# Four 13-bit pieces for the list by source, one-hots made four columns at a time, and 167 of 391 columns scattered by GpSimd

**Trace summary.** The page is one execution under the profiler, slowest core; times in us unless marked ns, Lnnn a source line. Parts: engine busy times, 40 slices in busy tenths (PEclk is TensorE's granted clock), DMA queues, the critical chain, the costliest instruction groups (busy, mean ns, idle before and its releaser), DMA issues. The chain is left out here.

```text
span 6499.0 us, 108814 instructions
## 1 busy us (share of the span) xinstructions
PE 4718.4 (73%) x21790; PEld 3703.7 (57%) x21791; DVE 3611.8 (56%) x12643; ACT 2538.9 (39%) x8675; POOL 3699.6 (57%) x3788
## 2 busy tenths in 40 slices
PE   3976664886788788576777888868655565556997
PEld 1544443675666666465555788867533354335876
DVE  7998887326555555647887444452455445544112
ACT  0975551115998899424554311112200010002222
POOL 4107771574775777374776477754277757771221
PEclk8989996997888788698999655559877777777998
DMA  2013332223344344333333111122233323342445
GB/s 53 3 33 102 103 102 64 79 55 115 106 106 92 101 106 106 72 110 120 104 104 84 27 8 8 8 19 78 93 105 105 105 65 105 105 100 84 176 170 175
DMA packets 300058, 562.04 MB, mean 86 GB/s; under 512 B 84760, under 2 KB 178626, under 8 KB 299586
## 3 DMA queue, kind: packets, MB, share of 16 engines
q0 software_dynamic: 167008, 401.55, 24.6%
q1 hardware_dynamic: 119852, 146.38, 6.9%
q10 hardware_dynamic: 13110, 13.08, 0.6%
HBM read 491.05 MB, written 69.70 MB: 86 GB/s over the span
## 5 line engine op out<-in xcount | busy, mean ns | idle before, releaser
L1080 PE MATMUL psM<-G,S 128*128 128x257 f32 (+3 forms) x6080 | 1939.2, 456 | 984.0 <-DMA G<-table_ones,ids 596.5
L1080 PEld LDWEIGHTS psM<-G,S 128*128 128x128 f32 x6080 | 1329.9, 251 | 1408.3 <-DVE acc L1111 620.5
L1111 DVE TENSOR_TENSOR acc<-acc,psM 128x257 f32 (+3 forms) x3068 | 1152.5, 376 | 1010.2 <-PE psM L1080 841.2
L1005 POOL DMA_INDIRECT G<-table_ones,ids x1248 | 1195.0, 958 | 757.9 <-ACT ids L952 402.4
L1005 POOL DMA_INDIRECT G<-table_gat,ids x840 | 809.6, 964 | 266.2 <-issue 252.4
L963 ACT ACTIVATE G<-G 128x64 f32<-128x64 f32 x3360 | 824.7, 333 | 6.8
L1005 POOL DMA_INDIRECT G<-table_ffn_gat,ids x548 | 521.3, 951 | 175.0 <-issue 144.7
L1579 DVE TENSOR_TENSOR ys<-psY,b2b 128x256 f32<-128x256 f32 x248 | 105.3, 425 | 801.2 <-PE psY L1518 746.7
L1459 POOL DMA_INDIRECT out_by_choice<-ys,to_choice x248 | 247.5, 998 | 526.3 <-DVE ys L1579 471.1
L1032 PEld LDWEIGHTS psE<-AD,St 128*128 128x128 f32 x2800 | 510.8, 263 | 27.8 <-issue 6.6
L1005 POOL DMA_INDIRECT G<-table_gcn,ids x416 | 400.5, 963 | 194.0 <-issue 125.8
(11 more groups left out here) (381 smaller groups left out, 7106.9 us busy)
## 6 DMA issues: line engine op xcount, KB each, us to landing
w1s<-in_L_ffn_W SPq DMA_DIRECT2D x32, 1024.0 KB, 8.9
w2s<-in_L_ffn_W SPq DMA_DIRECT2D x32, 1024.0 KB, 5.9
G<-table_ones,ids POOLq DMA_INDIRECT x1248, 2.8
land<-out_by_choice SPq DMA_DIRECT2D x75, 256.0 KB, 3.1
G<-table_gat,ids POOLq DMA_INDIRECT x840
rows_by_token<-XN SPq DMA_DIRECT2D x20, 640.0 KB, 3.3
G<-table_ffn_gat,ids POOLq DMA_INDIRECT x548, 2.4
G<-table_gcn,ids POOLq DMA_INDIRECT x416
```

The costliest lines, as they stand in the source:

```text
L1005: pool.indirect_dma_start(G[:, g, j, :], None, table, bass.IndirectOffsetOnAxis(ids[:, g, j:j + 1], 0)).then_inc(gathered[g], 16)
L1080: nc.tensor.matmul(psM[:, j, 0:W], S[:, g, j, :], G[:, g, j, :], start=True, stop=True).then_inc(summed, 1)
L1111: nc.vector.tensor_tensor(ab, ab, psM[:, n0 % EG, 0:W], ALU.add).then_inc(added, 1)
```

**Starting point.**

| | us |
|---|---|
| median of 3 runs | 6503.13 |
| the profiled execution | 6501.18 |
| its span, first to last instruction | 6499.0 |
| sorts on VectorE, start of the slot loop | 146.3 |
| end of the slot loop | 429.5 |
| first instruction of the next block | 438.5 |

**Reference program.**

```
edge_index = jnp.stack([src, dst])
x = x + _L0_gnn_ref(_layernorm(x, axis=-1), edge_weight, src, dst)
x = x + _L0_ffn_ref(...)   # mixture of experts, top 2 of 8
x = x + _L1_gnn_ref(...)   # attention over the edges, twice
...
def _L0_gnn_ref(x, values, row, col):
    msgs = values[:, None] * x[col]
    return jax.ops.segment_sum(msgs, row, num_segments=N_NODES)
```

**Change tried.**

`by_pool` of the list by source goes from 75 to 167, so the loop has 224 columns. The key and the weight are cut into four pieces of 13 bits (three of them from key and weight alone, `parts[1]` from both). Each piece is put at the top of the mantissa and the low exponent bits of an f32 whose other exponent bits are set (`UPPER`), so that it is exact in f16; `quarter_payload` builds the four, `join_quarters` takes them out of the sums. `split_payload` ends early for this list, and the pieces and the records' key are made ahead of `place_edges`. In the loop a step is now a group of four columns with a ring of two groups: VectorE makes `Pp` of four columns in one tensor_tensor, waits for it, makes two of the four pieces of the four columns in another tensor_tensor, and then four `Ot`; ScalarE makes the other two pieces with eight copies; TensorE runs 16 products into four banks. `Ot` lies in the room of the scan.

```diff
-    LA = Edges("by_src", 50000, 75, 2, False)
+    LA = Edges("by_src", 50000, 167, 2, False)
...
+            if e is LA:
+                return
...
+        def quarter_payload(link, v, ewi, parts):
+            p = [parts[:, :, k] for k in range(4)]
+            link(nc.vector.tensor_scalar(p[3], ewi, FIELD, UPPER, ALU.bitwise_and, ALU.bitwise_or))
+            link(nc.vector.tensor_scalar(p[2], ewi, 13, FIELD, ALU.logical_shift_left, ALU.bitwise_and))
+            link(nc.vector.tensor_scalar(p[2], p[2], UPPER, None, ALU.bitwise_or))
+            link(nc.vector.tensor_scalar(p[0], v["tk"][:, :], 13, FIELD, ALU.logical_shift_left, ALU.bitwise_and))
+            link(nc.vector.tensor_scalar(p[0], p[0], UPPER, None, ALU.bitwise_or))
+            link(nc.vector.tensor_scalar(p[1], v["tk"][:, :], KEY_TOP, UPPER, ALU.bitwise_and, ALU.bitwise_or))
+            link(nc.vector.tensor_scalar(v["ti"][:, :], ewi, 6, WT_TOP, ALU.logical_shift_right, ALU.bitwise_and))
+            link(nc.vector.tensor_tensor(p[1], p[1], v["ti"][:, :], ALU.bitwise_or))
+
+        def join_quarters(link, e, room, bits, got, there):
...
-                RING = 4
-                Pp = sb("Pp", [P, RING, P], F16)
-                Pk = sb("Pk", [P, RING, 5, P], F16)
-                Ot = sb("Ot", [P, RING, LA.tiles], F16)
-                psV = pb("psV", [P, 5, 512])
+                FOUR = 4
+                Pp = sb("Pp", [P, 2, FOUR, P], F16)
+                Pk = sb("Pk", [P, 2, FOUR, 4, P], F16)
+                Ot = ranked["scan"].rearrange("p t c -> p (t c)")[:, 0:2 * FOUR * LA.tiles].rearrange("p (r j t) -> p r j t", r=2, j=FOUR)
+                psV = pb("psV", [P, 4, 512])
...
+                            if e is LA:
+                                link(nc.vector.tensor_copy(rec[:, :, 0], v["tk"][:, 0:BYP]))
+                                quarter_payload(link, v, ewi, parts)
+                                dve.sem_inc(split, 1)
...
-                                link(nc.vector.scalar_tensor_tensor(out=rec[:, :, 0], in0=la["high"][:, 0:BYP], scalar=1024.0,
-                                                                    in1=la["low"][:, 0:BYP], op0=ALU.mult, op1=ALU.add))
...
-                        def place(n, r):
-
-                            nc.vector.tensor_scalar(Pp[:, r, :], iota16[:, 0:P], la["pos"][:, col(n)], None, ALU.is_equal).then_inc(placed_p, 1)
-                            nc.vector.tensor_scalar(Pk[:, r, 0, :], iota16[:, 0:P], la["pos"][:, col(n)], la["high"][:, col(n)], ALU.is_equal, ALU.mult)
-                            nc.vector.tensor_scalar(Pk[:, r, 1, :], iota16[:, 0:P], la["pos"][:, col(n)], la["low"][:, col(n)], ALU.is_equal, ALU.mult)
-                            nc.vector.tensor_scalar(Ot[:, r, :], iota16[:, 0:LA.tiles], la["tile"][:, col(n)], None, ALU.is_equal).then_inc(placed_t, 1)
...
+                        def place(i, r):
+
+                            n = r * FOUR if i is None else i * (2 * FOUR) + (2 * FOUR + r * FOUR)
+                            pos = la["pos"][:, col(n, FOUR)].unsqueeze(2).to_broadcast([P, FOUR, P])
+                            nc.vector.tensor_tensor(Pp[:, r, :, :], iota16[:, 0:P].unsqueeze(1).to_broadcast([P, FOUR, P]), pos, ALU.is_equal).then_inc(placed_p, 1)
+                            dve.wait_ge(placed_p, r + 1 if i is None else i * 2 + (r + 3))
+                            nc.vector.tensor_tensor(Pk[:, r, :, 0:2, :], Pp[:, r, :, :].unsqueeze(2).to_broadcast([P, FOUR, 2, P]),
+                                                    part_f[:, col(n, FOUR), 0:2].unsqueeze(3).to_broadcast([P, FOUR, 2, P]), ALU.mult)
+                            for j in range(FOUR):
+                                m = nc.vector.tensor_scalar(Ot[:, r, j, :], iota16[:, 0:LA.tiles], la["tile"][:, col(n + j)], None, ALU.is_equal)
+                            m.then_inc(placed_t, 1)
...
                         with dve.Fori(0, TURNS - 1) as i:
...
+                            for r in range(2):
+                                dve.wait_ge(moved, i * 2 + (r + 1))
+                                place(i, r)
...
+                            act.wait_ge(placed_p, r + 1 if i is None else i * 2 + (r + 3))
+                            for j in range(FOUR):
+                                n = r * FOUR + j if i is None else i * (2 * FOUR) + (2 * FOUR + r * FOUR + j)
+                                for k in range(2, 4):
+                                    m = nc.scalar.activation(Pk[:, r, j, k, :], Pp[:, r, j, :], ACT.Copy, scale=part_f[:, col(n), k])
...
+                            pe.wait_ge(placed_t, r + 1 if i is None else i * 2 + (r + 3))
+                            pe.wait_ge(scaled, r + 1 if i is None else i * 2 + (r + 3))
+                            for j in range(FOUR):
+                                for k in range(4):
+                                    m = nc.tensor.matmul(psV[:, k, 0:LA.tiles], Pk[:, r, j, k, :], Ot[:, r, j, :],
+                                                         start=first and j == 0, stop=last and j == FOUR - 1)
```

More of the change, by code:

```diff
@@ L258, in split_payload @@
             link(nc.vector.tensor_copy(dst["low"][:, cols], v["ti"][:, :]))
+        FIELD, UPPER, KEY_TOP, WT_TOP = 0x03FFE000, 0x3C000000, 0x000FE000, 0x03F00000
+        def quarter_payload(link, v, ewi, parts):
[8 more added lines that the diff above has]
+            link(nc.vector.tensor_tensor(p[1], p[1], v["ti"][:, :], ALU.bitwise_or))
@@ new lines, in join_quarters @@
+        def join_quarters(link, e, room, bits, got, there):
+            ID, DL, WT = planes[e.name]
+            f = [g.bitcast(I32) for g in got]
+            key_i, more, part, top = (room[:, k * e.tiles:(k + 1) * e.tiles].bitcast(I32) for k in range(4))
+            T = slice(0, e.tiles)
+            link(nc.vector.tensor_scalar(key_i, f[0], FIELD, 13, ALU.bitwise_and, ALU.logical_shift_right))
+            link(nc.vector.tensor_scalar(more, f[1], KEY_TOP, None, ALU.bitwise_and))
+            link(nc.vector.tensor_tensor(key_i, key_i, more, ALU.bitwise_or))
+            link(nc.vector.tensor_copy(more, there[:, :, 0]))
+            link(nc.vector.tensor_tensor(key_i, key_i, more, ALU.bitwise_or))
+            link(nc.vector.tensor_scalar(part, key_i, 8, None, ALU.logical_shift_right))
+            link(nc.vector.tensor_copy(ID[:, T], part))
+            link(nc.vector.tensor_scalar(part, key_i, 255, None, ALU.bitwise_and))
+            link(nc.vector.tensor_scalar(DL[:, T], part, 1.0, None, ALU.subtract))
+            link(nc.vector.tensor_scalar(bits[0], f[3], FIELD, None, ALU.bitwise_and))
+            link(nc.vector.tensor_scalar(bits[1], f[2], FIELD, 13, ALU.bitwise_and, ALU.logical_shift_right))
+            link(nc.vector.tensor_scalar(bits[2], f[1], WT_TOP, 6, ALU.bitwise_and, ALU.logical_shift_left))
+            for k in (1, 2):
+                link(nc.vector.tensor_tensor(bits[0], bits[0], bits[k], ALU.bitwise_or))
+            link(nc.vector.tensor_tensor(WT[:, T], bits[0].bitcast(F32), there[:, :, 1], ALU.add))
@@ L332, in setup @@
                 other[LA.name], other[LB.name] = key[LB.name], key[LA.name]
-                la = {n: sb(f"{n}_la", [P, LA.cols]) for n in ("pos", "tile", "high", "low")}
+                la = {n: sb(f"{n}_la", [P, LA.cols]) for n in ("pos", "tile")}
                 ewt = sb("ewt", [P, LA.cols])
@@ L337, in setup @@
                 BYP = LA.by_pool
-                wint = sb("wint", [P, LA.cols], I32)
-                wp = [sb(f"wp{k}", [P, LA.cols]) for k in range(3)]
+                parts = sb("parts", [P, LA.cols, 4], I32)
+                part_f = parts[:, :, :].rearrange("p n k -> p (n k)").bitcast(F32).rearrange("p (n k) -> p n k", k=4)
                 ioti = sb("ioti", [P, TMAX], I32)
@@ L364, in setup, with col @@
                 CH = LA.cols - BYP
-                TURNS = CH // RING
+                TURNS = CH // (2 * FOUR)
                 whole_rows = 50000 // LA.cols
-                def col(n):
-                    return slice(BYP + n, BYP + n + 1) if isinstance(n, int) else bass.ds(n + BYP, 1)
+                def col(n, w=1):
+                    return slice(BYP + n, BYP + n + w) if isinstance(n, int) else bass.ds(n + BYP, w)
                 with nc.Block() as block:
@@ L489, in _ @@
-                        for r in range(RING):
-                            place(r, r)
+                        def place(i, r):
[8 more added lines that the diff above has]
+                            m.then_inc(placed_t, 1)
@@ L491, in _ @@
+                        for r in range(2):
+                            place(None, r)
                         with dve.Fori(0, TURNS - 1) as i:
[L492 to L495, removed]
+                            for r in range(2):
+                                dve.wait_ge(moved, i * 2 + (r + 1))
+                                place(i, r)
@@ L496, in _ @@
+                        dve.wait_ge(moved, 2 * TURNS)
                         dve.wait_ge(back, 16)
```

(24 more changed lines are left out.)

9 lines of the change are left out of this document (removed).

**Predicted.** Three balanced engines bound the `setup` loop, and scatters would end it after the change. Unpacking moving from 429.5 to 357.8, less 0.1 for `join_quarters`, saves 71.6 us off the 6503.13 median: 6431.5, range 6400 to 6452.

**Outcome.** New time over old: 0.9861, so faster.

The changed kernel takes 6411.73 us (median of 4 runs, 6407.25 to 6413.66) against 6502.54 for the kernel before; the ratio is 0.9861, 95% interval 0.9847 to 0.9875. That is 90.8 us less; 71.6 were forecast. The profiled execution's span is 6411.9 us, 87.1 less than before; it is the longest of the four executions, so the traces show a little less than the medians.

The account below looks back on a forecast made before the run.

Parts of the forecast that it names:

- What bounds it, and what does afterwards: `setup`: three balanced engines set the loop's end before; afterwards the scatters end last, 27 us behind the products.
- forecast's own signs of being wrong: `psV` as releaser of the unpacking, more than 60 scatters behind the loop, or a group other than 3.2 us.
- The sort ahead of the loop: `setup` before the loop: steps ahead of `place_edges` add net 2.1 us (dear end 3.5); loop starts at 145.0 instead of 146.3.
- The group: New loop: a ring of two groups limits it to 3.19 us a group, above VectorE's 2.94; last product done at 330.3.
- hand-overs: New loop: waits between engines on a slot's way round, 0.14, some 0.1 and 0.04 us, within 6.37 us a slot.
- The scatters: GpSimd in `setup`: 136 still to issue at loop start, last ends at 353.6, VectorE starts unpacking at 357.8.
- two scatters a group, one per 1.6 us, stable: New loop: requests wait for two-source products; 56 groups take 112 scatters, the other 24 follow at 1.26 us, 30.2 us.
- Scatters not held up: Rival: scatters in the new loop keep 1.335 us each, list back at 330.5; saved 98.5, total 6404.6; chance 0.19.
- VectorE sets the pace: Rival: shorter hand-overs, 2.94 us a group with two scatters each; saved 85, total 6418; no separate chance given.
- One a group: Rival: one scatter per loop group, 56 in the loop and 80 after; saved about 1, total 6502; chance 0.06.
- shut out: Rival: no scatter gets in during VectorE's loop, 136 follow it; 69 us later than now, total 6572; chance 0.04.
- the signs: Unpacking at 356 to 360 us, released by the list's load; two GpSimd rows per `Pk`; some 24 undisturbed scatters after the loop.

Follow-up runs that it names:

- second trace of the changed kernel: The changed kernel run again unaltered, on the same chip as the kernel with four ring groups and PSUM inputs: 6414.12 us, 0.9876 of before.
- ring of four: The changed kernel with a ring of four groups instead of two, both product inputs in SBUF: 6427.3 us, 0.9883 of before.
- PSUM kernel: The changed kernel with positions and first two pieces of the loop columns copied to PSUM, ring of two groups: 6406.14 us, 0.9848 of before.

**Why the prediction was right, and where it was off.**

**What bounds it, and what does afterwards: right, the second by luck.** The loop set the end of `setup`; afterwards the list's load does, named by the releaser of the first unpacking row. But it does so by 1.9 us where 27 were forecast, and the pause behind the 113th scatter, which the forecast did not have, is 2.66 of the scatters' time: take it off, and the releaser is `psV`, one of the forecast's own signs of being wrong. (In the second trace of the changed kernel, below, the list would still be the later one, by 0.5.) Behind `setup` the spans drift by 1.4 us in all, which the forecast put at nothing.

**The sort ahead of the loop: right in kind, near its dear end.** The steps that store with a stride of four words took 0.51 to 0.52 us (0.55 with the wait), where I took 0.40 with the wait, from a stride of two words in the earlier trace rows:

```profile
56.57 0.52 DVE L268 TENSOR_SCALAR parts<-ewt 128x391 int32<-128x391 int32 x1
...
59.88 0.36 DVE L274 TENSOR_SCALAR ti_r<-ewt 128x391 int32<-128x391 int32 x1
```

The same kind of step with a dense output stands below it at 0.36; so of the seven one-source steps that I counted as strided, six are. The two-source OR, strided too, took 1.06 us to the next step instead of 0.61. `place_edges` began 3.2 us later instead of 2.1, and the loop at 145.9 instead of 145.0.

**The group: the right limit, 0.16 us too cheap.** The ring does set it, not VectorE (the ring of four shows both). The hand-overs were mis-sized: 0.59 us a way round, not 0.28; 3.35 us a group, not 3.19. Over 56 groups that is 9.0 us: the products end at 339.3 instead of 330.3. (The loop's start, 0.9 later, and what the loop takes beside its groups, 5.8 instead of 6.7, cancel.)

**The scatters: the right mechanism, the wrong count.** This is the step that failed: "two scatters a group, one per 1.6 us, stable". The measured pace is (336.07 - 146.07) / 135 = 1.41 us, from the 32nd to the last, and 1.39 without the pause; 136 were left at the loop's start, as counted. I had drawn the groups as even. With a ring of two they aren't: one follows the other at once, the next waits for TensorE, and with 3.06 and 3.64 us in turn five requests find their way where I had four. Where the groups are even, in the ring of four, it is exactly two a group. That the unevenness does it is read from the rows: the ring of four makes the group shorter as well, and even groups of 3.35 us were not run. The 135 steps took 190.0 us instead of the 207.5 forecast, 17.5 less; that the 32nd scatter began 1.0 later gives back 1.0. Together that is -16.6 at the last scatter's end (337.0 against 353.6). All that follows, 1.22 to SyncE's issue and 2.9 to the landing, was as forecast. `join_quarters` took 8.3 us (8.6).

**The rivals.** "Scatters not held up" is wrong as a mechanism and nearer as a time: 6404.6 is 7 us from the measured 6411.7, the forecast's 6431.5 is 20. Held scatters were forecast to cost 27 us against the old pace (1.335); measured, the new loop's holds cost 6 us more than the old loop's, and the pause 2.7. "Right" holds for what the long rows are made of and for the range, which took in both cases, not for the size. "VectorE sets the pace" is what the ring of four makes, and there it costs time. "One a group" and "shut out" did not occur; single scatters did wait for a whole `Pk` (2.00 us), 4 of some 100 between 160 and 300 us. Of the signs, the releaser came true. The unpacking at 356 to 360 us, two GpSimd rows per `Pk`, and 24 undisturbed scatters behind the last `Ot` did not (341.2, five per two, one).

**The rule of the Trainium skill.** That a `tensor_tensor` doesn't stall a DMA issued by GpSimd (the Trainium skill, "SBUF — State Buffer", section "Who interferes with whom", its reason marked as inferred) doesn't hold for these indirect DMAs: with one input moved to PSUM a scatter falls from 1093 to 975 ns. The same section of the Trainium skill also says that a VectorE instruction with two SBUF inputs contends with a GpSimd instruction that reads SBUF; with that the same two numbers agree. That it is the reading of the indices that waits is my inference; it wasn't tried by itself, nor was a direct DMA.

**What to carry over.**

When an engine that stood idle is given work until two chains end together, the gain is mostly the columns moved (77 us here) and not the cheaper inner loop (11 us); run the move alone first. Where one engine's instructions hold up another's at their start, a mean price per instruction is not enough: write down both periods and see how they lock, since a faster loop can make its neighbour slower, as the ring of four did here, by 15 us. When two paces are compared, look first for a single long gap in one of them, as the pause here. The second input of a broadcast product may lie in PSUM at no cost to the product (1222 ns against 1235), and that frees GpSimd's requests (975 against 1093).

**What the runs showed of the hardware that was not expected.**

- A scatter seems to be held only at its start. Held by `Pp` it takes 1.43 us instead of 0.96, and its last 0.70 lie beside the next product (215.26 to 215.96) at no further cost. Read so, `Pp`'s hold ends 0.56 us after its start (215.00, from 214.53 + 1.43 - 0.96), ahead of the end of its row of 0.68, and `Pk`'s 1.10 after, ahead of the end of its row of 1.22.
- A request 0.02 us behind the start of a `Pk` still gets in, and it is VectorE that then waits 0.05 us (1.27 instead of 1.22). One 0.06 us behind is held through (the rows of 2.00).
- One-source steps hold a scatter too, for less: 0.10 us when the request comes 0.08 behind the start of an `Ot` (the 1.06 of the PSUM kernel), 0.17 when it comes 0.05 behind one in the old loop (1.13).
- It goes the other way as well: an `Ot` that begins about 0.6 us behind a scatter's start takes 0.50 us instead of 0.32 (51 of 51 in the ring of four).
- Behind the 113th scatter of the list GpSimd is idle for 2.96 us instead of 0.30, in all seven traces that have one.
- Integer steps of 391 elements stored at a stride of four words took 0.52 us, at a dense output 0.36.
- In the loop `Pk` starts 0.83 us after `Pp` (202.48 to 203.31), ahead of it 0.73 (145.91 to 146.64), with the same two instructions and the same wait between them; what the 0.10 is was not tried.
